# Cross-attention scores with rotary parts stacked by head, the exp bias from the masked pass, and a later rotation

### What is the reference?

```python
# x: (2048 tokens, 512), ctx: (2048, 512); 8 sequences of 256 keys; 16 heads, HD = 128, R = 64
kv_c = kv @ W_kvc                       # 128 latent columns
q_c = q @ W_dq                          # 192 latent columns
q_nope = q_c @ W_uq;  q_rope = rope(q_c @ W_qr)
k_nope = kv_c @ W_uk; v = kv_c @ W_uv;  k_rope = rope(kv_c @ W_kr)   # k_rope is shared by the heads
scores = (q_nope @ k_nope.T + q_rope @ k_rope.T) / sqrt(192)
scores = where(0 <= seg_id - key <= 8, scores, -1e30)
out = (softmax(scores) @ v) @ W_o
# rope(x1, x2) = (x1 cos - x2 sin, x1 sin + x2 cos), halves of 32
```

### What does the change do?

The score products put the plain part first, for each head, and then two rotary products per head: `qr[:, h]` has 128 rows, the high part of the head's 64 rotary rows in one half and their low part in the other, and `kr` carries its 64 rows twice. The second latent products use all 128 rows. The masked pass yields the negated, scaled minimum as exp bias. VectorE rotates in quarters of 32 rows, and does so after the first half of the split transposes and the first two output additions.

```diff
@@ segment attention, VectorE (cross attention likewise, with X_SCALE)
-    ins = dve.tensor_tensor_reduce(..., mask[:, :], 1.0, -3e38, ALU.add, ALU.max, mx[:, h, t:t + 1])
-ins.then_inc(max_done, 1)
-dve.wait_ge(max_done, 2 * g + h + 1)
-dve.tensor_scalar(nb[:, h, :], mx[:, h, :], -ATT_SCALE, None, ALU.mult).then_inc(nb_done, 1)
+    ins = dve.tensor_tensor_reduce(..., mask[:, :], -ATT_SCALE, 3e38, ALU.add, ALU.min, nb[:, h, t:t + 1])
+ins.then_inc(nb_done, 1)
@@ both exponentials, ScalarE: scale=ATT_SCALE / X_SCALE becomes
+    scale=-1.0
@@ rotate, VectorE
-H = P // 2
 dve.tensor_tensor(rot, ps, table("cos", slice(0, P)), ALU.mult)
-dve.tensor_tensor(rot_swap[0:H, :], ps[H:P, :], table("sin", slice(0, H)), ALU.mult)
-return dve.tensor_tensor(rot_swap[H:P, :], ps[0:H, :], table("sin", slice(H, P)), ALU.mult)
+S = P // 4
+for to, of in ((0, 1), (1, 0), (2, 3), (3, 2)):
+    rows = slice(to * S, (to + 1) * S)
+    ins = dve.tensor_tensor(rot_swap[rows, :], ps[of * S:(of + 1) * S, :], table("sin", rows), ALU.mult)
@@ cross_attention, GpSimd rotary
 pool.tensor_tensor(rot[:, :], rot[:, :], rot_swap[:, :], ALU.add).then_inc(rot_sum, 1)
-pool.wait_ge(qr_hi, gc + 1)
-pool.tensor_tensor(qr[1][:, :], rot[:, :], qr[0][:, :].bitcast(F32), ALU.subtract).then_inc(qr_ready, 1)
+for h in range(2):
+    own, other = own_half(h), own_half(1 - h)
+    pool.wait_ge(qr_hi, 2 * gc + h + 1)
+    pool.tensor_tensor(qr[other, h], rot[own, :], qr[own, h].bitcast(F32), ALU.subtract).then_inc(qr_ready, 1)
+    pool.wait_ge(qr_ready, 2 * gc + h + 1)
+    alone(pool, lone["pool"])
@@ cross_attention, ScalarE rotary
-act.activation(qr[0][:, :], rot[:, :], ACT.Copy).then_inc(qr_hi, 1)
+for h in range(2):
+    own = own_half(h)
+    act.activation(qr[own, h], rot[own, :], ACT.Copy).then_inc(qr_hi, 1)
@@ cross_attention, ScalarE step: rotary(g + 1) after the high parts of all four transposes
     for i in range(4):
         act.activation(probT[0][:, i], pt_ps[i % 2][:, :], ACT.Copy).then_inc(pt_hi, 1)
-        if i == 1 and nxt:
-            rotary(g + 1)
+    if nxt:
+        rotary(g + 1)
@@ cross_attention, VectorE step
-    if nxt:
-        rotary(g + 1)
     for b in range(2):
         for i in (2 * b, 2 * b + 1):
             (low part of transpose i)
         if not is_at(g, 0):
             output(g - 1, before, (2 * b, 2 * b + 1))
+        if b == 0 and nxt:
+            rotary(g + 1)
@@ cross_attention, TensorE short_chunk
-return pe.matmul(out[:, :], weight[:HALF], T["qc"][1][:HALF, 1, tok], start=False, stop=True)
+return pe.matmul(out[:, :], weight, T["qc"][1][:, 1, tok], start=False, stop=True)
@@ cross_attention, TensorE step
-pe.wait_ge(qr_ready, g + 1)
 for t in range(CT):
-    mm3(pe, s_ps[t % 2][:, :], both(qr, ALL, tok), [kr, both heads' blocks], True, False)
     for h in range(2):
-        mm = mm3(pe, s_ps[t % 2][:, h * KEYS:(h + 1) * KEYS], both(qa, ALL, h, tok), both(T["kvT"], ALL, keys), False, h == 1)
+        mm3(pe, at, both(qa, ALL, h, tok), both(T["kvT"], ALL, keys), True, False)
+        pe.wait_ge(qr_ready, 2 * g + h + 1)
+        pe.matmul(at, qr[:, h, tok], T["kr"][0][:, keys], start=False, stop=False)
+        mm = pe.matmul(at, qr[:, h, tok], T["kr"][1][:, keys], start=False, stop=True)
```

More of the change, by code:

```diff
@@ L227, in segment_attention @@
         probT = sb("probT", [P, 2, CT * P])
-        mx = sb("mx", [P, 2, CT])
         nb = sb("nb", [P, 2, CT])
@@ L255, in segment_attention @@
         s_done = sem("s_done")
-        max_done = sem("max_done")
         nb_done = sem("nb_done")
@@ L415, in step @@
                         ins = act.activation(prob[:, h, t, :], prob[:, h, t, :], ACT.Exp,
-                                             bias=nb[:, h, t:t + 1], scale=ATT_SCALE,
+                                             bias=nb[:, h, t:t + 1], scale=-1.0,
                                              accum_out=rs[:, h, t:t + 1])
@@ L489, in step @@
                         ins = dve.tensor_tensor_reduce(prob[:, h, t, :], s_ps[h][:, t * P:(t + 1) * P],
-                                                       mask[:, :], 1.0, -3e38, ALU.add, ALU.max,
-                                                       mx[:, h, t:t + 1])
-                    ins.then_inc(max_done, 1)
-                    dve.wait_ge(max_done, 2 * g + h + 1)
-                    dve.tensor_scalar(nb[:, h, :], mx[:, h, :], -ATT_SCALE, None,
-                                      ALU.mult).then_inc(nb_done, 1)
+                                                       mask[:, :], -ATT_SCALE, 3e38, ALU.add, ALU.min,
+                                                       nb[:, h, t:t + 1])
+                    ins.then_inc(nb_done, 1)
                 for h in range(2):
@@ L941, in latents @@
         away = sb("away", [P, TILES, KEYS])
-        rows_of = sb("rows_of", [P, 2])
         kv_ps, tok_ps, kr_ps = ([ctx.enter_context(nc.psum_tensor(f"k_{n}{i}", [P, 512], F32)) for i in range(2)]
@@ L976, in _ @@
             sp.dma_start(ids_i[:, :], d["ids"]).then_inc(small_loaded, 16)
-            sp.dma_start(rows_of[:, :], d["rows_of"]).then_inc(small_loaded, 16)
             sp.dma_start(T["raw"][:, :, :], d["xw"][0]).then_inc(T["raw_loaded"], 16)
@@ L996, in _ @@
             context(0)
-            act.wait_ge(small_loaded, 80)
+            act.wait_ge(small_loaded, 64)
             for c in range(CHUNKS):
@@ L1013, in _ @@
                 act.wait_ge(kr_ready, c + 1)
-                for h in range(2):
-                    act.activation(T["kr"][0][:, 2 * c:2 * c + 2, h, :], r3(kr[:, :], KEYS), ACT.Copy,
-                                   scale=rows_of[:, h:h + 1]).then_inc(kr_hi, 1)
+                act.activation(T["kr"][0][:, cols(c)], kr[:, :], ACT.Copy).then_inc(kr_hi, 1)
         @block.vector
@@ L1029, in _ @@
             context(0)
-            dve.wait_ge(small_loaded, 80)
+            dve.wait_ge(small_loaded, 64)
             dve.tensor_copy(ids[:, :], ids_i[:, :]).then_inc(ids_step, 1)
@@ L1056, in _ @@
                 dve.tensor_tensor(kr[:, :], rot[:, :], rot_swap[:, :], ALU.add).then_inc(kr_ready, 1)
[L1057 to L1062, removed]
+                dve.wait_ge(kr_hi, c + 1)
+                dve.tensor_tensor(T["kr"][1][:, cols(c)], kr[:, :], T["kr"][0][:, cols(c)].bitcast(F32),
+                                  ALU.subtract).then_inc(kr_split, 1)
         @block.tensor
@@ L1093, in table @@
         return T[name][rows, :].unsqueeze(1).to_broadcast([rows.stop - rows.start, 2, KEYS])
-    H = P // 2
+    S = P // 4
     dve.tensor_tensor(r3(rot[:, :], KEYS), r3(ps[:, :], KEYS), table("cos", slice(0, P)), ALU.mult)
-    dve.tensor_tensor(r3(rot_swap[0:H, :], KEYS), r3(ps[H:P, :], KEYS), table("sin", slice(0, H)), ALU.mult)
-    return dve.tensor_tensor(r3(rot_swap[H:P, :], KEYS), r3(ps[0:H, :], KEYS), table("sin", slice(H, P)),
-                             ALU.mult)
+    for to, of in ((0, 1), (1, 0), (2, 3), (3, 2)):
+        rows = slice(to * S, (to + 1) * S)
+        ins = dve.tensor_tensor(r3(rot_swap[rows, :], KEYS), r3(ps[of * S:(of + 1) * S, :], KEYS),
+                                table("sin", rows), ALU.mult)
+    return ins
 def cross_attention(nc, X, d, T):
@@ L1133, in cross_attention @@
         qa = parts("qa", [P, 2, CHUNK])
-        qr = parts("qr", [P, CHUNK])
+        qr = sb("qr", [P, 2, CHUNK], F32R)
         rot = sb("rot", [P, CHUNK])
@@ L1139, in cross_attention @@
         ao = parts("ao", [P, 2, 512])
-        mx = sb("mx", [P, CT, 2])
         nb = sb("nb", [P, CT, 2])
@@ L1158, in cross_attention @@
         qr_hi, qr_ready = sem("qr_hi"), sem("qr_ready")
-        s_done, max_done, nb_done = sem("s_done"), sem("max_done"), sem("nb_done")
+        s_done, nb_done = sem("s_done"), sem("nb_done")
         exp_done, rr_done, p_ready = sem("exp_done"), sem("rr_done"), sem("p_ready")
@@ L1181, in folds_a, with own_half @@
             return c == 2 and not is_at(p, PAIRS - 1)
+        def own_half(h):
+            return slice(h * HALF, (h + 1) * HALF)
         @block.sync
@@ L1208, in rotary @@
                 pool.tensor_tensor(rot[:, :], rot[:, :], rot_swap[:, :], ALU.add).then_inc(rot_sum, 1)
-                pool.wait_ge(qr_hi, gc + 1)
-                pool.tensor_tensor(qr[1][:, :], rot[:, :], qr[0][:, :].bitcast(F32),
-                                   ALU.subtract).then_inc(qr_ready, 1)
+                for h in range(2):
+                    own, other = own_half(h), own_half(1 - h)
+                    pool.wait_ge(qr_hi, 2 * gc + h + 1)
+                    pool.tensor_tensor(qr[other, h], rot[own, :], qr[own, h].bitcast(F32),
+                                       ALU.subtract).then_inc(qr_ready, 1)
+                    pool.wait_ge(qr_ready, 2 * gc + h + 1)
+                    alone(pool, lone["pool"])
             def step(g, p, c, nxt):
@@ L1249, in step @@
                         ins = act.activation(prob[:, t, h, :], prob[:, t, h, :], ACT.Exp,
```

(32 more changed lines are left out.)

### What does the profiler show before the change?

One profiled execution on the slowest core, in us unless ns is written; L12 is line 12 of the kernel. 1 busy time (PEld: TensorE's weight loads), 2 busy tenths in 40 slices (PEclk: granted clock), 3 DMA queues, 4 the chain that ended last, 5 costly groups with the idle time before them and its releaser, 6 DMA issues. The chain is left out here.

```text
span 2030.2 us, 31148 instructions
## 1 busy us (share of the span) xinstructions
PE 1845.7 (91%) x10561; PEld 1541.0 (76%) x10574; DVE 1136.7 (56%) x3164; ACT 935.1 (46%) x2230; POOL 413.5 (20%) x349
## 2 busy tenths in 40 slices
PE   4999999999999998899956999999999999926885
PEld 3899998989998897788844777777777777725664
DVE  7343444343344333766545666667666676654886
ACT  3444444444444443533234444444444444445764
POOL 0020212021121200000001323233233332302442
PEclk9999999999999999899976999999999999967998
DMA  4101101010101010454212000000000000020000
GB/s 169 73 22 62 51 21 52 21 52 21 62 21 52 21 62 32 155 166 145 77 44 86 22 24 3 21 3 21 23 3 21 3 21 0 1 103 1 22 26 37
DMA packets 33411, 92.22 MB, mean 45 GB/s; under 512 B 3025, under 2 KB 4689, under 8 KB 31569
## 3 DMA queue, kind: packets, MB, share of 16 engines
q1 hardware_dynamic: 33360, 91.58, 12.6%
HBM read 66.41 MB, written 25.17 MB: 45 GB/s over the span
## 5 line engine op out<-in xcount | busy, mean ns | idle before, releaser
L1216 POOL TENSOR_TENSOR head_raw<-head_raw,x_rr 128x512 f32<-128x512 f32 x128 | 133.3, 1041 | 307.7 <-DVE x_rr L1299 307.7
L1249 ACT ACTIVATE head_raw<-head_raw,x_nb 128x256 f32<-128x256 f32 x256 | 128.3, 502 | 96.5 <-DVE x_nb L1319 96.5
L489 DVE CUSTOM_DVE_ANT_0 a_prob<-a_s,a_mask 128x128 f32<-128x128 f32 x256 | 59.1, 287 | 186.8 <-PE a_s L569 185.0
L346 POOL TENSOR_TENSOR a_prob<-a_prob,a_rr 128x512 f32<-128x512 f32 x64 | 66.7, 1041 | 467.0 <-DVE a_rr L498 467.0
L48 PE MATMUL a_bank<-a_wv_hi,xT_hi 128*128 128x256 f32 x512 | 145.7, 285 | 0.0
L49 PE MATMUL a_bank<-a_wv_lo,xT_hi 128*128 128x256 f32 x512 | 143.1, 279 | 0.0
L50 PE MATMUL a_bank<-a_wv_hi,xT_lo 128*128 128x256 f32 x512 | 142.8, 279 | 0.0
L396 ACT ACTIVATE a_e<-a_bank 128x256 f32<-128x256 f32 x128 | 48.9, 382 | 196.5 <-PE a_bank L50 193.6
L1314 DVE CUSTOM_DVE_ANT_0 head_raw<-x_s,t_mask 128x256 f32<-128x256 f32 x256 | 98.6, 423 | 51.3 <-PE x_s L50 44.7
L415 ACT ACTIVATE a_prob<-a_prob,a_nb 128x128 f32<-128x128 f32 x256 | 99.2, 389 | 59.1 <-DVE a_nb L494 59.1
L48 PE MATMUL o_ps<-o_wo_hi,o_head_hi 128*128 128x512 f32 x256 | 101.9, 398 | 11.7 <-DVE o_wo_lo L828 11.7
(11 more groups left out here) (293 smaller groups left out, 5397.4 us busy)
## 6 DMA issues: line engine op xcount, KB each, us to landing
attT<-a_att SPq DMA_DIRECT2D x32, 512.0 KB, 2.7
head_raw<-attT SPq DMA_DIRECT2D x16, 1024.0 KB, 6.6
head_raw<-in_xw SPq DMA_DIRECT2D x8, 1024.0 KB, 4.7
X<-in_x SPq DMA_DIRECT2D x4, 1024.0 KB, 8.3
raw_q<-in_wq SPq DMA_DIRECT2D x8, 512.0 KB, 3.6
raw_k<-in_wk SPq DMA_DIRECT2D x8, 512.0 KB, 4.4
raw_v<-in_wv SPq DMA_DIRECT2D x8, 512.0 KB, 5.2
X<-in_wo SPq DMA_DIRECT2D x1, 4096.0 KB, 13.6
```

Source lines behind the costliest of these rows:

```text
L346: pool.tensor_tensor(prob[:, h], prob[:, h], rr[:, h, :].unsqueeze(2).to_broadcast([P, CT, P]), ALU.mult).then_inc(p_ready, 1)
L489: ins = dve.tensor_tensor_reduce(prob[:, h, t, :], s_ps[h][:, t * P:(t + 1) * P], mask[:, :], 1.0, -3e38, ALU.add, ALU.max, mx[:, h, t:t + 1])
L1216: pool.tensor_tensor(prob[:, t], prob[:, t], rr[:, t, :].unsqueeze(2).to_broadcast([P, 2, KEYS]), ALU.mult).then_inc(p_ready, 1)
L1249: ins = act.activation(prob[:, t, h, :], prob[:, t, h, :], ACT.Exp, bias=nb[:, t, h:h + 1], scale=X_SCALE, accum_out=rs[:, t, h:h + 1])
```

### How fast was the old version?

| what | value |
|---|---|
| median of three runs | 2032.96 us |
| profiled execution, its own time | 2031.96 us |
| its span | 2030.2 us |
| TensorE matmul busy | 1845.7 us, 91% |
| VectorE busy | 1136.7 us, 56% |
| ScalarE busy | 935.1 us, 46% |
| GpSimd busy | 413.5 us, 20% |
| granted TensorE clock, mean | 0.962 of full speed |

### What was predicted before the run?

The prediction took a closed chain through the rotation, about 20.1 us, to bound cross attention's steps after the change, so plain steps gain nothing. Fold steps gain 20 us over eight pairs, giving 2012 us, range 1985 to 2027.

### What happened to the run time?

Change in run time: -0.64%.

| | before | after |
|---|---|---|
| median, us | 2033.37 (4 runs) | 2019.96 (4 runs, 2017.83 to 2022.26) |
| ratio to before, 95% interval | | 0.9936, 0.9918 to 0.9953 |
| profiled execution, own time / span, us | 2031.96 / 2030.2 | 2022.26 / 2020.5 |
| cross attention, us from the span's start | 1086.7 to 1787.2 | 1088.7 to 1772.3 |

The account below looks back on a forecast made before the run.

Parts of the forecast that it names:

- TensorE sets the pace before: Cross attention: TensorE's matmuls run unbroken but for one wait per head pair, 8.4 us in all; plain step about 20.1 us.
- A score tile goes from 1.40 to 1.17 us: Cross attention on TensorE: score tiles of 2560 columns instead of 3072 take 1.17 us instead of 1.40, gaining 0.9 per step.
- The half-height product costs 0.30 us, three times a step: Cross attention on TensorE: with the product ahead it takes 0.76 us, two full ones 0.46; three places give 0.9.
- The closed chain: Cross attention: rotary queries through TensorE, VectorE, GpSimd, ScalarE and back take about 20.1 us; TensorE idles some 2 us per step.
- Rows of 64 cost as much as 128: VectorE's rotation in cross attention: five operations of 0.7 us each, because 64 rows take as long as 128.
- The fold steps: Cross attention, weight folding: about 1.5 us gained where transposes waited, about 1 after the value products; eight pairs give 20.
- The latents' share: The latents' part of the kernel: its share of the change in time is within 2 us.
- Segment attention loses only work off the path: Segment attention: the change takes away only VectorE work that is off the path.

### Why was the prediction right, with its terms?

Predicted were 2012 us (1985 to 2027) and faster by over 0.2% at 0.87; measured were 2019.96, 13.4 us less than before. The direction and the mechanism held: TensorE is relieved, and a chain through the rotation of the next step's queries gives most of that back. Some of its terms missed, as said below. Cross attention runs 32 steps, four chunks of queries for each of eight pairs of heads; the weights of a pair are folded (multiplied together) in the first and the third chunk, and the second and the fourth have no such products.

**The main cause.** The gain comes from the second latent product, which multiplies all 128 rows instead of 64. Alone, in the kernel before, it made the kernel 25.3 us faster (2033.2 to 2007.9). The rest of the change on top of it costs 12.1 us (2007.9 to 2020.0), although it takes score work from TensorE; without the 128-row product the rest made the kernel 27.6 us slower than before (2060.8 against 2033.2). The reason is the rotation: it has five VectorE operations of 0.69 us instead of three, two GpSimd subtractions of 1.28 instead of one of 1.29, and starts behind two output additions. With three operations in place of five, and nothing else changed in work, the changed kernel took 1975.5 us, 44.5 less, 41 of them in cross attention. With the last GpSimd subtraction cut from 512 to 128 columns it took 2002.5, with VectorE's work as it was. With the 64-row product put back into it, it took 40.8 us more. So work on any of the three engines counts where it lies on the chain, and the step is not set by one engine's load. In the second chunk GpSimd is off the path, and VectorE's rotation is still on it.

**TensorE sets the pace before.** Right: it waited 8.4 us in all of cross attention's steps at the transposes, and 1.2 us less of TensorE's work per step was worth 0.7 to 1.25 us. A plain step took 20.21 us, not 20.1.

**A score tile goes from 1.40 to 1.17 us.** Nearly: 1.20, and 1.29 for the third tile of a step (from start to start in the timeline after), so 0.7 to 0.8 us per step instead of 0.9.

**The half-height product costs 0.30 us, three times a step.** Too small: 0.41. The prediction took two gaps, into the product and behind it, and left out the third, 0.34 us where 0.23 is normal. Put back into the changed kernel it cost 40.8 us, 1.2 in every step. Together TensorE was offered some 65 us (1.23 + 0.8 in 32 steps), not 58. The Trainium skill, TensorEngine Tiling (Array Packing), section Key Properties, says that changing the tiling mode drains TensorE; its section Available Configurations has 128 rows and 64 rows as modes of their own. The profile shows 64*128 for the short product and 128*128 for its neighbours, and the three widened gaps agree with a drain; their size is this trace's, and no run here shows the drain apart.

**The closed chain takes about 20.1 us, so a plain step gains nothing.** Right in kind and close in size: the fourth chunk went from 20.21 to 20.33 us. In the step read from the timeline after, TensorE stands still for 0.7 us before the value products and for 0.8 us at the second head's rotary scores, where some 2 us were forecast. Of the 0.2 us beyond the sum, 0.1 stands at the third score tile, which needs the bank that the mask pass of the first tile frees; the rest was not separated.

**Rows of 64 cost as much as 128.** Right, and 32 as much. The row that the prediction named for it shows VectorE on 64 rows alone; the other sizes are in the traces: on VectorE the quarter swaps of 32 rows took 687 ns, the half swaps 684 to 693, the operation on all 128 rows 681 to 692. The Trainium skill, VectorE: DVE Perf Modes, in Why `tensor_reduce` can't reduce along partition axis, describes each of the 128 partition lanes as a pipeline of its own along the free dimension; equal times for 32, 64 and 128 rows agree.

**The fold steps gain 1.5 and 1.0 us per pair.** Nearly: 1.38 in the third chunk, and 0.88 in the first and second together. With 0.12 lost in the fourth that is 2.1 us per pair, where 2.5 were forecast; cross attention as a whole gained 16.9 us, where 20 were.

**The latents' share is within 2 us.** Somewhat more: from its first instruction to its last, their stage took 48.7 us with the old code (in two kernels) and 51.5 to 51.6 with the new (in five), 2.9 us longer. In each of their four chunks VectorE has two further swaps and one low part less, one operation of 0.69 us more. The sum of the prediction held nothing for this.

**Segment attention loses only work off the path.** The stage ended at 807.4 and 808.5 us in the two kernels with the old exp bias, and between 804.5 and 806.7 in the five with the new one; in the profiled pair 0.7 us earlier. The bias was not tried alone, so what it is worth stays open.

**What was not in the sum: the feed-forward.** Its code is unchanged, yet in the profiled executions it took 243.0 us before and 248.2 after. Its last stretch, before and then after (stretch, length, busy us and instructions of PE, PEld, DVE, ACT and POOL, granted clock, DMA share, GB/s):

```profile
1987.20:2030.20 43.00, 25.04 (x149) 16.54 (x150) 24.02 (x55) 14.23 (x19) 7.79 (x4) 0.88 0.10 38
```

```profile
1972.30:2020.50 48.20, 29.01 (x157) 18.77 (x157) 25.55 (x56) 15.81 (x21) 8.93 (x5) 0.78 0.09 33
```

The granted clock was 0.78 instead of 0.88 of 2.4 GHz. In the five kernels of the experiments the stage took 243.4 to 248.8 us, with the same code. What decides between them stays open, and the change need not be the cause: thirteen further runs of the kernel before alone spread from 2029.3 us of span at a mean granted clock of 0.966 to 2033.2 at 0.961. In the two profiled executions 16.9 us gained, 2.0 lost by the later start of cross attention and 5.2 lost here give the 9.7 us between the spans. That profiled execution was the slowest of the changed kernel's four; the medians differ by 13.4, which leaves about 1.5 us for this stage, an estimate from 16.9 - 2.0 - 13.4.

### What carries over to other kernels?

Before counting what a busy engine saves, follow each value that one step of a loop makes for the next around the loop once, with every hand-over: if that loop is as long as the step, look at what the change does to the loop, on every engine that it passes. Work put onto it was paid in full here (the 64-row product, 40.8 us), although TensorE stood still for 1.5 us in a plain step. Try the parts of a bundled change one by one: here one line alone was worth 25.3 us, and the bundle with it 13.4. Stacking parts to save TensorE columns cost the side engines whole operations, as fewer rows made none of them shorter.

### What did the runs show of the hardware beyond that?

- One matmul of 64 rows in a stream of matmuls of 128 rows (fp32r, 512 columns) widened three gaps, from 0.23 to 0.33, 0.43 and 0.34 us, 0.41 us in all.
- GpSimd's subtraction took 1293 ns on 128 rows of 512 columns in the kernel before and 1282 on 64 rows of 512 columns in the changed kernel, but 457 ns on 64 rows of 128 columns: a quarter of the columns is a third of the time.
- With the rotation ahead of the split transposes TensorE stood idle for 2.3 us in seven steps. In five of them the granted clock fell from 2.4 to 1.2 GHz soon after, and such a step took 1.3 to 1.6 us longer than the two others.
- The same feed-forward code took between 243.0 and 248.8 us of the span in seven kernels that differ only ahead of it.
